# A two-layer mixture-of-experts kernel: the second convolution's slope and clamp taken for two pairs of rows at once, its normalisations moved from VectorE to ScalarE, and a conversion of indices left out

## Chip, cores, metric

The kernel runs as one launch on one core of a Trainium2 chip. The metric is device time in microseconds. Three runs of the kernel before gave 1647.82 us (median), from 1646.19 to 1648.3.

## What is computed

The input is 16 images of 128 channels and 24x24 pixels. The reference, cut to its frame:

```
x = x + L0_conv(ln_c(x))                  # depthwise 7x7
t = to_tokens(x); t = t + L0_ffn(ln_t(t)) # 8 experts, the best 2 per token, silu
x = from_tokens(t)
x = x + L1_conv(ln_c(x))                  # up 2x by a separable filter, bias, slope 0.2, gain, clamp, down 2x
t = to_tokens(x); t = t + L1_ffn(ln_t(t)) # 8 experts, the best 2 per token, silu gate
```

with `ln` = (v - mean) / sqrt(var + eps) over the 128 channels, and in `L1_conv`

```
y = up(x) + bias
y = where(y >= 0, y, 0.2 * y) * sqrt(2)
y = clip(y, -256, 256)
out = down(y)
```

## The kernel before

The program is a row of stages, with a barrier between them: `conv0_phase`, `route0_phase` (normalise, choose experts, scatter each token's row to its experts' regions), `expert_phase` for layer 0, `conv1_phase`, `expert_phase` for layer 1, `combine_phase`. The change lies in `conv1_phase`, and in one line of `route_pick` (L522), which `route0_phase` also calls.

`conv1_phase` (L1010) does the second convolution and, on its results, the routing of layer 1. The images go in four groups of four (`IMAGE_GROUPS`, `IG`). A tile holds the pixels of five image rows (120, the last of an image 96) on the partitions and 4 images x 128 channels = 512 columns. Each group has five tiles, q = 0 to 4, so there are 20 in all.

The upsampled image has 58 rows, taken as 29 pairs p per group (`PAIRS`). For one pair TensorE's `up` (L1112) multiplies one or two tiles by filter matrices, in three products of split values each, into one of two accumulators `ps_y`. ScalarE's `copy_y` (L1168) copies it into the ring `a`, which has two places. VectorE's `leaky` (L1218) does the slope (a SCALAR_TENSOR_TENSOR, max of 0.2a and a) into the ring `c` of ten places, then the clamp (a TENSOR_SCALAR in place). TensorE's `down` (L1126), eight steps later (`LAG`), multiplies `c` by the downsampling matrices into one or two of three accumulators `ps_z`.

All engines walk through the same steps n = 0 to 28 of a group (`turns`, L1055), and each has its own `step(it, n)` that says what it does at n, in a fixed order. The work on a tile hangs on such steps as well:

- before the convolution, for tile q: VectorE adds up statistics at step 5q-8 (`norm_measure`, L399), ScalarE takes the root at 5q-6, VectorE takes the reciprocal and applies the norm at 5q-5 (`norm_scale` and `normalise`, L1204: four TENSOR_SCALAR of 128 columns each, in `norm_apply`, L427), ScalarE rounds to the high part at 5q-4 (`high_x`), VectorE makes the low part at 5q-3 (`low_x`), and `up` reads both from 5q on;
- after it, with s the step of the tile's last `down`: VectorE adds the result to `x` and measures it at s+1 (`sum_z`, L1229), the root is at s+2, VectorE applies the second norm at s+3 (`route_normalise`, L472: the copy of the `dest` numbers, then `norm_apply`), ScalarE copies the rows and TensorE turns the tile at s+4 (`route_turn`, L492, at the end of its step), `route_logits` is at s+7, VectorE's `route_pick` at s+7 (best two, and L535 turns their indices from integers into floats before the comparison at L536), `route_ranks` on TensorE at s+9, and `route_place` at s+9, after which GpSimd scatters the tile with eight indirect DMAs (`route_scatter`, L586).

s is 17, 22, 27 for q = 0, 1, 2, and 3 and 7 of the group after for q = 3 and 4, so steps 0 to 13 hold more of this work than steps 14 to 28. GpSimd also adds the experts' answers to `x` (L1005, L1007) ahead of `norm_measure`. Each engine runs its own queue in order: an instruction that waits holds all behind it.

The two norms as they are applied, and the slope and clamp of one pair:

```
nc.vector.tensor_scalar(out[:, t, :], x[:, t, :], m.mv[0:px, t, 0:1], m.rstd[0:px, t:t + 1], ALU.subtract, ALU.mult)   # L431, t = 0 to 3
nc.vector.scalar_tensor_tensor(c[0:PPX, p % R, :], a[0:PPX, p % 2, :], 0.2, a[0:PPX, p % 2, :], ALU.mult, ALU.max)     # L1223
nc.vector.tensor_scalar(c[0:PPX, p % R, :], c[0:PPX, p % R, :], clamp, -clamp, ALU.min, ALU.max)                      # L1226
```

## Time and profile before

| | us |
|---|---|
| median of three runs | 1647.82 |
| span of the profiled execution | 1726.5 |
| of it `conv1_phase`, about 885 to 1385 | 500 |
| VectorE busy in these 500 | 375.0 |
| TensorE busy in these 500 | 372.9 |
| ScalarE busy in these 500 | 167.9 |

The profile is of one execution, whose own time the profile gives as its span, from the first instruction to the last, 1726.5 us; nothing else of it is on record. It is 78.7 us longer than the median of the runs. Times in rows are us from the start of the span. A group of rows gives busy time and the mean of one instruction, then the idle time just before them on their engine and what ended it.

### The profile page before, as it was taken

The page shows a single profiled execution, that of the slowest core. Times are in us where ns is not written, and L with a number is a line of the kernel's source. Part 1 is how long each engine was busy: PE and PEld are TensorE (multiplying, and loading weights), DVE is VectorE, ACT ScalarE, POOL GpSimd, SP SyncE. Part 2 cuts the span into 40 slices and gives each one's busy share as a digit, 9 for nine tenths or more (in the row PEclk, how much of TensorE's full clock was granted, in tenths as well). Part 3 has the DMA queues.
Part 4 walks back from the last instruction along what each step waited for, and adds up shares of the span by engine and source line. Part 5 has one row for each costly group of instructions (what it writes and reads, how often), then busy time and mean ns, then how long its engine had stood idle before and what let it go on. Part 6 is the DMA issues. An engine that isn't in the chain of part 4 may idle for free. (4 is left out here: it accounts for less than half of the span.)

```text
span 1726.5 us, 31708 instructions
## 1 busy us (share of the span) xinstructions
PE 1207.4 (70%) x6568; PEld 956.4 (55%) x6569; DVE 1106.1 (64%) x4125; ACT 587.5 (34%) x1099; POOL 699.3 (41%) x680
## 2 busy tenths in 40 slices
PE   4799903223222999999946979889797089999940
PEld 4799902212122999998934545455454067777730
DVE  7677704434345666666648688787876467777754
ACT  4233303323231444444432234334344134444320
POOL 0100005565574444444434045345554535555530
PEclk9899955555555999999976989989898589999975
DMA  4033297121111222222232011121011122222239
GB/s 200 22 107 106 64 121 273 53 58 55 39 44 46 66 62 62 62 63 60 62 128 79 1 46 51 28 58 42 26 32 31 40 73 74 75 79 71 73 103 261
DMA packets 139200, 129.26 MB, mean 75 GB/s; under 512 B 56291, under 2 KB 119012, under 8 KB 138214
## 3 DMA queue, kind: packets, MB, share of 16 engines
q1 hardware_dynamic: 89396, 79.76, 16.9%
q0 software_dynamic: 19968, 39.44, 7.0%
q10 hardware_dynamic: 29778, 9.45, 2.7%
q14 instruction: 41, 0.34, 0.1%
q8 instruction: 17, 0.28, 0.1%
HBM read 78.66 MB, written 50.99 MB: 75 GB/s over the span
## 5 line engine op out<-in xcount | busy, mean ns | idle before, releaser
L594 POOL DMA_INDIRECT routed<-r_xn,r_slot x320 | 333.3, 1042 | 346.6 <-DVEq L583 233.9
L823 POOL DMA_INDIRECT answers<-e_y,e_dest x304 | 291.1, 958 | 347.1 <-ACT e_y L922 272.9
L972 DVE COPY e_ht<-e_ps_ht 128x512 f32<-128x512 f32 (+1 forms) x304 | 169.5, 558 | 180.9 <-PE e_ps_ht L859 156.7
L867 PE MATMUL e_ps_y<-w,e_ht 128*128 x1824 | 258.6, 278 | 13.4 <-DVE e_ht L972 7.4
L867 PEld LDWEIGHTS e_ps_y<-w,e_ht 128*128 128x128 f32 x1824 | 228.6, 192 | 20.1 <-issue 18.8
L1135 PE MATMUL c_pz<-c_c,down 116*120 116x512 f32 (+1 forms) x392 | 199.7, 627 | 0.0
L922 ACT ACTIVATE e_y<-e_ps_y,e_weight 128x128 f32<-128x128 f32 x304 | 111.8, 368 | 217.7 <-issue 117.9
L859 PE MATMUL e_ps_ht<-ident,e_h 128*128 128x128 f32 x912 | 150.8, 274 | 6.0 <-DVE e_h L958 5.5
L849 PE MATMUL e_ps_h<-w1h,e_xl 128*128 x308 | 150.9, 490 | 1.1 <-issue 0.7
L1109 PE MATMUL c_py<-c_xh,gl 121*116 121x512 f32 (+1 forms) x196 | 124.1, 633 | 39.1 <-DVE c_xl L1215 27.1
L859 PEld LDWEIGHTS e_ps_ht<-ident,e_h 128*128 128x128 f32 x912 | 115.4, 141 | 56.0 <-DVE e_h L958 10.7
L557 PE MATMUL r_ps_rank<-r_picked,before 120*120 120x32 bf16 (+1 forms) x40 | 9.9, 248 | 177.7 <-DVEq L539 150.1
L842 PE MATMUL e_ps_x<-ident,e_xg 128*128 128x128 f32 x310 | 86.0, 277 | 67.3 <-DMA e_xg<-routed 67.3
L1171 ACT ACTIVATE c_a<-c_py 116x512 f32<-116x512 f32 x116 | 69.0, 595 | 184.9 <-PE c_py L1109 159.0
L851 PE MATMUL e_ps_h<-w1h,e_xh 128*128 x308 | 123.5, 401 | 0.0
L850 PE MATMUL e_ps_h<-w1l,e_xh 128*128 x308 | 122.8, 399 | 0.0
L1223 DVE SCALAR_TENSOR_TENSOR c_c<-c_a 116x512 f32<-116x512 f32 x116 | 86.9, 749 | 52.1 <-ACT c_a L1171 41.1
L917 ACT ACTIVATE e_h<-e_ps_h 128x512 f32<-128x512 f32 x154 | 92.0, 597 | 61.1 <-PE e_ps_h L851 60.5
L557 PEld LDWEIGHTS r_ps_rank<-r_picked,before 120*120 120x120 bf16 (+1 forms) x40 | 6.1, 152 | 186.3 <-DVEq L539 155.3
L498 PE MATMUL r_ps_t<-ident,r_xn 120*128 120x120 f32 (+1 forms) x160 | 35.0, 362 | 95.3 <-DVE r_xn L431 83.3
L1135 PEld LDWEIGHTS c_pz<-c_c,down 116*120 116x120 f32 (+1 forms) x392 | 70.2, 187 | 52.5 <-issue 43.6
L950 DVE TENSOR_TENSOR e_xl<-e_ps_x,e_xh 128x128 fp32r<-128x128 f32 x310 | 90.3, 291 | 10.7
(134 smaller groups left out, 2445.4 us busy)
## 6 DMA issues: line engine op xcount, KB each, us to landing
e_xg<-routed SPq DMA_DIRECT2D x318, 66.0 KB
answers<-answers SPq DMA_DIRECT2D x32, 480.0 KB
c_w<-in_w SPq DMA_DIRECT2D x32, 448.0 KB
c_x<-in_xh SPq DMA_DIRECT2D x4, 1536.0 KB
routed<-r_xn,r_slot POOLq DMA_INDIRECT x320
answers<-e_y,e_dest POOLq DMA_INDIRECT x304
x<-x SPq DMA_DIRECT2D x96, 48.0 KB
w1l<-in_w SPq DMA_DIRECT2D x2, 2048.0 KB, 10.3
```

The lines of the kernel that those rows point to most:

```text
L594: ro.nc.gpsimd.indirect_dma_start(ro.xs, bass.IndirectOffsetOnAxis(ap=ro.slot[0:px, q, c:c + 1], axis=0), ro.xn[0:px, q, k, t, :], None).t ...
L823: nc.gpsimd.indirect_dma_start(ys, bass.IndirectOffsetOnAxis(ap=dest[:, s:s + 1], axis=0), y[:, s, :], None).then_inc(stored[s], 16)
L849: nc.tensor.matmul(ps_h[i][:], xl[:, i, :], wt.w1h[:, bass.ds(w, FF)], start=True, stop=False)
L850: nc.tensor.matmul(ps_h[i][:], xh[:, i, :], wt.w1l[:, bass.ds(w, FF)], start=False, stop=False)
L851: nc.tensor.matmul(ps_h[i][:], xh[:, i, :], wt.w1h[:, bass.ds(w, FF)], start=False, stop=True).then_inc(h_ready, 1)
L859: ins = nc.tensor.transpose(ps_ht[s % 2][:, c * P:(c + 1) * P], h[:, s % 2, c * P:(c + 1) * P], r.ident[:])
L867: ins = nc.tensor.matmul(ps_y[s % 2][:, 0:P], ht[:, s % 2, c * P:(c + 1) * P], wt.w2[:, bass.ds(w + c * P, P)], start=c == 0, stop=c == ch ...
L917: nc.scalar.activation(h[:, i, :], ps_h[i][:], ACT.Silu).then_inc(hid_ready, 1)
L922: nc.scalar.activation(y[:, s % U, :], ps_y[s % 2][:, 0:P], ACT.Copy, scale=weight[:, s % U:s % U + 1]).then_inc(y_ready, 1)
L972: nc.vector.tensor_copy(ht[:, s % 2, :], ps_ht[s % 2][:, 0:HID]).then_inc(ht_ready, 1)
L1109: ins = nc.tensor.matmul(out, w[0:k, wcols], v, start=start and n == 0, stop=stop and n == 2)
L1135: ins = nc.tensor.matmul(ps_z[q % 3][0:rows, :], r.down[0:PPX, m * TPX:m * TPX + rows], c[0:PPX, p % R, :], start=p == ROWS * q, stop=p == ...
```

## The change

- `a` becomes a ring of three places of two pairs each. `copy_y` still copies one pair; `leaky` runs once for two pairs (14 times a group, and once for pair 28 alone), with 1024 columns in each of its two instructions. TensorE's `down` waits for the batch of its pair.
- Both norms are applied by ScalarE. VectorE makes `shift` = -mean x rstd after the reciprocal (`norm_shift`, one instruction of 4 columns), and ScalarE does four ACTIVATE of 128 columns with scale `rstd` and bias `shift` (`norm_apply_by_act`). The steps stay, so ScalarE waits, within the same step, for what VectorE does at it. The copy of `dest` stays on VectorE. `route0_phase` keeps its norm on VectorE.
- `route_pick` compares the integer indices directly; the conversion at L535 and one wait go, in both routing stages.
- The table's scratch tile `passed` shares the place of `a`.

```
-        a, c = sb("a", [P, 2, NC]), sb("c", [P, R, NC])
+        R, ARING = 10, 3
+        BATCHES = (PAIRS + 1) // 2
+        batch_of = lambda b: range(2 * b, min(2 * b + 2, PAIRS))
+        a, c = sb("a", [P, ARING, 2, NC]), sb("c", [P, R, NC])
...
+def norm_shift(m, dve, ig, q):
+    px = pixels(q)
+    m.nc.vector.scalar_tensor_tensor(m.shift[0:px], m.mv[0:px, :, 0], -1.0, m.rstd[0:px], ALU.mult, ALU.mult
+                                     ).then_inc(m.shifted, 1)
+
+def norm_apply_by_act(m, act, ig, q, out, x):
+    px = pixels(q)
+    need(act, m.shifted, QT * ig + q + 1, m.act_beat)
+    for t in range(IG):
+        ins = m.nc.scalar.activation(out[:, t, :], x[:, t, :], ACT.Identity, bias=m.shift[0:px, t:t + 1],
+                                     scale=m.rstd[0:px, t:t + 1])
+    ins.then_inc(m.applied, 1)
...
-    ch.after(nc.vector.tensor_copy(ro.at[0:px].rearrange("p (t k) -> p t k", k=2), ro.top_at[0:px, :, 0:2]))
-    ch.after(nc.vector.tensor_tensor(ro.onehot[0:px].rearrange("p t k e -> p (t k) e"), ro.r.iota8[0:px],
-                                     ro.at[0:px].unsqueeze(2).to_broadcast([px, CHOICES, EXPERTS]), ALU.is_equal))
+    ch.after(nc.vector.tensor_tensor(ro.onehot[0:px], ro.r.iota8[0:px].rearrange("p (t k) e -> p t k e", k=2),
+                                     ro.top_at[0:px, :, 0:2].unsqueeze(3).to_broadcast([px, IG, 2, EXPERTS]), ALU.is_equal))
...
             def down(ig, p):
-                need(pe, y_clip, PAIRS * ig + p + 1)
+                need(pe, y_clip, BATCHES * ig + p // 2 + 1)
...
             def copy_y(ig, p):
                 need(act, y_raw, PAIRS * ig + p + 1)
-                need(act, y_leaky, PAIRS * ig + last_user(p, 2, PAIRS) + 1)
-                nc.scalar.activation(a[0:PPX, p % 2, :], ps_y[p % 2][0:PPX, :], ACT.Copy).then_inc(y_copied, 1)
+                need(act, y_leaky, BATCHES * ig + last_user(p // 2, ARING, BATCHES) + 1)
+                nc.scalar.activation(a[0:PPX, p // 2 % ARING, p % 2, :], ps_y[p % 2][0:PPX, :], ACT.Copy).then_inc(y_copied, 1)
...
                     route_copy_turned(ro, act, ig, q)
+                for ig, q in due(it, n, SCALE):
+                    normalise(ig, q)
+                for ig, q in due(it, n, after(3)):
+                    route_normalise_by_act(ro, act, ig, q)
                 for ig, q in due(it, n, after(8)):
                     route_exponent(ro, act, ig, q)
...
-            def leaky(ig, p):
+            def leaky(ig, b):
+                i, clamp, ps = BATCHES * ig + b, 256.0 / GAIN, batch_of(b)
+                need(dve, y_copied, PAIRS * ig + ps[-1] + 1)
+                need(dve, down_done, PAIRS * ig + max(last_user(p, R, PAIRS) for p in ps) + 1)
+                out = c[0:PPX, ps[0] % R:ps[0] % R + len(ps), :]
+                raw = a[0:PPX, b % ARING, 0:len(ps), :]
+                nc.vector.scalar_tensor_tensor(out, raw, 0.2, raw, ALU.mult, ALU.max).then_inc(y_leaky, 1)
                 need(dve, y_leaky, i + 1)
+                nc.vector.tensor_scalar(out, out, clamp, -clamp, ALU.min, ALU.max).then_inc(y_clip, 1)
...
                 for ig, p in pair(it, n):
-                    leaky(ig, p)
+                    if p == batch_of(p // 2)[-1]:
+                        leaky(ig, p // 2)
                 for ig, q in due(it, n, SCALE):
                     norm_scale(lnc, dve, ig, q)
-                    normalise(ig, q)
+                    norm_shift(lnc, dve, ig, q)
                 for ig, q in due(it, n, after(3)):
                     norm_scale(ro.norm, dve, ig, q)
-                    route_normalise(ro, dve, ig, q)
+                    norm_shift(ro.norm, dve, ig, q)
+                    route_dest(ro, dve, ig, q)
```

VectorE's queue at step 5 of a group, in the loop over groups (`c_c` and `c_a` are the rings `c` and `a`, `lnc` the norm ahead of the convolution; REGISTER_ALU and ISA rows only set addresses and counts), before:

```order
L105 REGISTER_ALU x2
L1223 SCALAR_TENSOR_TENSOR c_c<-c_a 116x512
L1226 TENSOR_SCALAR c_c<-c_c 116x512
L424 RECIPROCAL lnc_rstd<-lnc_rstd 120x4
L105 REGISTER_ALU
L431 TENSOR_SCALAR c_xf<-x,lnc_mv,lnc_rstd 120x128 x4
L529 MAX r_top<-r_ps_l 120x8 x4
```

and with the change:

```order
L105 REGISTER_ALU x2
L1264 SCALAR_TENSOR_TENSOR c_c<-c_a 116x1024
L105 REGISTER_ALU
L1266 TENSOR_SCALAR c_c<-c_c 116x1024
L424 RECIPROCAL lnc_rstd<-lnc_rstd 120x4
L105 REGISTER_ALU
L439 SCALAR_TENSOR_TENSOR lnc_shift<-lnc_mv,lnc_rstd 120x4
L562 MAX r_top<-r_ps_l 120x8 x4
```

The four operations of the norm have become one of 4 columns, the slope and clamp of pairs 4 and 5 stand together (there is none at step 4), and `route_pick` follows directly.

ScalarE's queue at steps 24 and 25 of the first group (`c_py` is `ps_y`, `ln` the second norm, `r_ex` the weights' exponential), before:

```order
L1171 ACTIVATE c_a<-c_py 116x512
L416 ACTIVATE ln_rstd<-ln_rstd 120x4
L1171 ACTIVATE c_a<-c_py 116x512
L1166 ACTIVATE c_xh<-c_xf 120x512
L548 ACT_TABLE_LOAD
L548 ACTIVATE r_ex<-r_gap 120x4
```

and with the change:

```order
L1214 ACTIVATE c_a<-c_py 116x512
L416 ACTIVATE ln_rstd<-ln_rstd 120x4
L448 ACTIVATE c_xf<-x,lnc_shift,lnc_rstd 120x128 x4
L1214 ACTIVATE c_a<-c_py 116x512
L1209 ACTIVATE c_xh<-c_xf 120x512
L448 ACTIVATE r_xn<-x,ln_shift,ln_rstd 120x128 x4
L580 ACT_TABLE_LOAD
L580 ACTIVATE r_ex<-r_gap 120x4
```

The four ACTIVATE of the first norm, the first of which waits for VectorE's `shift`, now stand between the copies of pairs 24 and 25, and those of the second norm between pair 25's copy and the exponential. No table load is added: there are 49 in either program.

## Rows read from the trace of the kernel before

**Rows 1.** Span and mean clock of the core.
```profile
core 0: 1726.5 us, clock 0.833
```

**Rows 2.** Stretches of the convolution: length, busy us (instructions) of PE, PEld, DVE, ACT, POOL; PE clock.
```profile
907.40:950.60 43.20, 30.14 (x80) 19.45 (x81) 38.13 (x71) 9.71 (x19) 21.09 (x14) 0.70 0.27 73
950.60:997.00 46.40, 46.17 (x160) 26.73 (x160) 31.97 (x123) 14.05 (x28) 0.00 (x0) 1.00 0.00 1
997.00:1055.90 58.90, 46.20 (x159) 26.86 (x158) 50.24 (x192) 22.29 (x38) 32.02 (x30) 0.83 0.20 52
1055.90:1103.60 47.70, 47.16 (x173) 27.64 (x173) 38.53 (x147) 18.21 (x32) 21.11 (x20) 1.00 0.14 39
1103.60:1162.60 59.00, 43.98 (x159) 26.44 (x158) 48.92 (x188) 22.54 (x39) 32.05 (x30) 0.83 0.19 52
...
1210.20:1263.30 53.10, 42.72 (x159) 25.10 (x159) 46.75 (x184) 22.50 (x39) 29.70 (x28) 0.90 0.11 29
...
1310.20:1385.00 74.80, 22.51 (x98) 12.64 (x96) 40.38 (x185) 17.89 (x22) 43.48 (x39) 0.62 0.16 43
```

**Rows 3.** Timeline of PE in a clear stretch: start, length, first product of two steps.
```profile
951.75 0.80 PE L1109 MATMUL c_py<-c_xh,gl 120*116 120x512 f32 x1
...
954.87 0.80 PE L1109 MATMUL c_py<-c_xh,gl 120*116 120x512 f32 x1
```

**Rows 4.** Waits from 997 to 1055.9: us in total, times, longest.
```profile
PE r_ps_rank L557 <- DVEq L539: 5.7, 2, 3.1
PE r_ps_t L498 <- DVE r_xn L431: 4.8, 3, 2.1
...
DVE c_c L1223 <- ACT c_a L1171: 2.5, 4, 1.4
...
ACT r_xn L489 <- DVE r_xn L431: 8.2, 2, 5.0
```

**Rows 5.** Groups of instructions, 885 to 1385: busy us, mean ns of one; idle before.
```profile
L1223 DVE SCALAR_TENSOR_TENSOR c_c<-c_a 116x512 f32<-116x512 f32 x116 | 86.9, 749 | 52.1 <-ACT c_a L1171 41.1 <-issue 7.4 <-DVE r_slot L582 2.6
...
L1171 ACT ACTIVATE c_a<-c_py 116x512 f32<-116x512 f32 x116 | 69.0, 595 | 184.9 <-PE c_py L1109 159.0 <-remote 15.4 <-issue 7.4
L1226 DVE TENSOR_SCALAR c_c<-c_c 116x512 f32<-116x512 f32 x116 | 63.9, 551 | 4.6 <-DVE c_c L1223 0.7
...
L431 DVE TENSOR_SCALAR c_xf<-x,lnc_mv,lnc_rstd 120x128 f32<-120x128 f32 (+3 forms) x80 | 25.7, 399 | 1.1 <-issue 0.5
...
L431 DVE TENSOR_SCALAR r_xn<-x,ln_mv,ln_rstd 120x128 f32<-120x128 f32 (+3 forms) x80 | 24.1, 367 | 0.0
...
L535 DVE CAST r_at<-r_top_at 120x8 f32<-120x8 uint32 (+1 forms) x20 | 5.3, 264 | 3.7 <-issue 3.4 <-DVE r_top_at L532 0.3
```

**Rows 6.** The same view, whole span: two lengths of one VectorE operation on two sources.
```profile
L1215 DVE TENSOR_TENSOR c_xl<-c_xf,c_xh 120x512 fp32r<-120x512 f32 (+1 forms) x20 | 13.7, 686 | 0.7 <-ACT c_xh L1166 0.7
...
L1259 DVE TENSOR_TENSOR w1l<-w1l,w1h 128x4096 fp32r<-128x4096 f32 x1 | 4.4, 4405 | 0.0
```

**Rows 7.** The same view, whole span: ScalarE at 128, 512 and 4 columns.
```profile
L922 ACT ACTIVATE e_y<-e_ps_y,e_weight 128x128 f32<-128x128 f32 x304 | 111.8, 368 | 217.7 <-issue 117.9 <-PE e_ps_y L867 93.3 <-DMA routed<-blank 6.3
...
L489 ACT ACTIVATE r_xn<-r_xn 120x512 f32<-120x512 f32 (+1 forms) x40 | 25.2, 630 | 87.1 <-DVE r_xn L431 68.4 <-issue 18.8
...
L416 ACT ACTIVATE ln_rstd<-ln_rstd 120x4 f32<-120x4 f32 (+1 forms) x40 | 8.2, 204 | 106.5 <-DVE ln_rstd L409 91.5 <-issue 14.4
```

**Rows 8.** Timeline of the head, around 930.
```profile
927.12 5.88 DVE L1226 TENSOR_SCALAR c_c<-c_c 116x512 f32<-116x512 f32 x1
...
928.18 4.49 POOL L468 MEMSET r_xn<- 128x5280 f32 x1
```

**Rows 9.** Waits from 885 to 1385, one row of TensorE's.
```profile
PE c_py L1109 <- ACT c_a L1171: 12.0, 2, 7.8
```

**Rows 10.** The first routing stage, 240 to 510: the conversion, and GpSimd's wait for VectorE.
```profile
L535 DVE CAST r_at<-r_top_at 120x8 f32<-120x8 uint32 (+1 forms) x19 | 3.3, 174 | 27.7 <-remote 27.7
...
POOL routed L594 <- DVEq L583: 51.2, 8, 7.5
```

**Rows 11.** GpSimd's wait for VectorE in the convolution's end, 1308 to 1385.
```profile
POOL routed L594 <- DVEq L583: 26.9, 3, 20.4
```

More of the change, by code:

```diff
@@ L41 @@
 DEST, WEIGHT = P, P + 1
-NORM_STEPS, PICK_STEPS, PLACE_STEPS = 3, 6, 4
+NORM_STEPS, PICK_STEPS, PLACE_STEPS = 3, 5, 4
 CGS, CIN, RPAD = 4, 32, 32
@@ L393, in __init__ @@
         self.stats, self.mv = sb("stats", [P, IG, 6]), sb("mv", [P, IG, 2])
-        self.rstd = sb("rstd", [P, IG])
+        self.rstd, self.shift = sb("rstd", [P, IG]), sb("shift", [P, IG])
         self.chain, self.beat = sem(f"{name}_chain"), sem(f"{name}_beat")
-        self.var_ready, self.std_ready, self.applied = (sem(f"{name}_{n}") for n in ("var", "std", "applied"))
+        self.var_ready, self.std_ready, self.shifted, self.act_beat, self.applied = (sem(f"{name}_{n}") for n in ("var", "std", "shift", "act_beat", "applied"))
 def norm_measure(m, dve, ig, q, x):
@@ L469, in route_clear, with route_dest @@
     ro.nc.gpsimd.memset(ro.earlier[:], 0.0).then_inc(ro.cleared, 1)
-def route_normalise(ro, dve, ig, q):
+def route_dest(ro, dve, ig, q):
     px = pixels(q)
@@ L480, in route_normalise, with route_normalise_by_act @@
         ro.r.dest[0:px, bass.ds(QT * ig + q, 1), :].rearrange("p a (t k) -> p k (a t)", k=2))
+def route_normalise(ro, dve, ig, q):
+    px = pixels(q)
+    route_dest(ro, dve, ig, q)
     norm_apply(ro.norm, dve, ig, q, ro.xn[0:px, q, 0, :, 0:P],
                     ro.r.x[0:px, bass.ds(QT * ig + q, 1)].rearrange("p a t c -> p (a t) c"))
+def route_normalise_by_act(ro, act, ig, q):
+    px = pixels(q)
+    if isinstance(ig, int) and ig == 0 and q == 0:
+        act.wait_ge(ro.cleared, 2)
+    need(act, ro.scattered[q], 16 * CHOICES * ig)
+    norm_apply_by_act(ro.norm, act, ig, q, ro.xn[0:px, q, 0, :, 0:P],
+                      ro.r.x[0:px, bass.ds(QT * ig + q, 1)].rearrange("p a t c -> p (a t) c"))
 def route_copy_rows(ro, act, ig, q):
@@ L1159, in _, with normalise @@
             ins.then_inc(bias_high, 1)
+            def normalise(ig, q):
+                px = pixels(q)
+                need(act, xl_ready, QT * ig + last_user(q, 2, QT) + 1)
+                if isinstance(ig, int) and ig == 0 and q < 2:
+                    act.wait_ge(bias_split, 1)
+                x = r.x[0:px, bass.ds(QT * ig + q, 1)].rearrange("p a t c -> p (a t) c")
+                norm_apply_by_act(lnc, act, ig, q, xf[0:px, q % 2].rearrange("p (t c) -> p t c", c=P), x)
             def high_x(ig, q):
@@ L1202, in measure @@
                 norm_measure(lnc, dve, ig, q, r.x[0:pixels(q), bass.ds(g, 1)].rearrange("p a t c -> p (a t) c"))
-            def normalise(ig, q):
-                px = pixels(q)
-                need(dve, xl_ready, QT * ig + last_user(q, 2, QT) + 1)
-                if isinstance(ig, int) and ig == 0 and q < 2:
-                    dve.wait_ge(bias_split, 1)
-                x = r.x[0:px, bass.ds(QT * ig + q, 1)].rearrange("p a t c -> p (a t) c")
-                norm_apply(lnc, dve, ig, q, xf[0:px, q % 2].rearrange("p (t c) -> p t c", c=P), x)
             def low_x(ig, q):
@@ L1216, in low_x @@
                                         ).then_inc(xl_ready, 1)
-            def leaky(ig, p):
-                i, clamp = PAIRS * ig + p, 256.0 / GAIN
-                need(dve, y_copied, i + 1)
-                need(dve, down_done, PAIRS * ig + last_user(p, R, PAIRS) + 1)
-                nc.vector.scalar_tensor_tensor(c[0:PPX, p % R, :], a[0:PPX, p % 2, :], 0.2, a[0:PPX, p % 2, :],
-                                               ALU.mult, ALU.max).then_inc(y_leaky, 1)
+            def leaky(ig, b):
[5 more added lines that the diff above has]
+                nc.vector.scalar_tensor_tensor(out, raw, 0.2, raw, ALU.mult, ALU.max).then_inc(y_leaky, 1)
                 need(dve, y_leaky, i + 1)
-                nc.vector.tensor_scalar(c[0:PPX, p % R, :], c[0:PPX, p % R, :], clamp, -clamp, ALU.min, ALU.max
-                                        ).then_inc(y_clip, 1)
+                nc.vector.tensor_scalar(out, out, clamp, -clamp, ALU.min, ALU.max).then_inc(y_clip, 1)
             def sum_z(ig, q):
```

11 lines of the change are left out of this document (6 added, 5 removed).

## The prediction

> **What bounds the kernel now.** The profiled execution's span is 1726.5 us [rows 1], 78.7 us over the median of the runs, 1647.8. The trace doesn't say where the runs are quicker. I make the sum in microseconds of the profiled execution and take the same number off the median.
>
> I first cut the second convolution into stretches by what its steps hold [rows 2]. The reader is to compare TensorE's busy time with the length of each row. In the stretch from 1055.9 TensorE is busy for 47.16 of 47.70 us at full clock: these are steps 14 to 28 of a group, of which there are four, and the row from 950.6 shows a second. TensorE bounds them, and its products of two successive steps start 3.12 us apart [rows 3]. In the stretch from 997.0 (steps 0 to 13 of the second group) TensorE is busy for 46.20 of 58.90 us, and the mean of its granted clock falls to 0.83 (1.00 is 2.4 GHz, so some of it ran at the lower level, 1.2). VectorE is busy for 50.24 of them. The stretches from 1103.6 and 1210.2 are the same steps of the later groups, 59.0 and 53.1 us long. I call these the crowded stretches, and steps 14 to 28 the clear ones. The head from 907.4 has TensorE busy for 30.1 of 43.2 us and VectorE for 38.1.
>
> Next I read who waits in a crowded stretch [rows 4]. TensorE waits for VectorE's `route_pick` (5.7 us) and for its second norm (4.8 us). ScalarE waits 8.2 us for the same norm, once 5.0. VectorE waits for ScalarE's copies for 2.5 us of 58.9. So VectorE is late there, and TensorE and ScalarE wait for it. A microsecond taken from VectorE should shorten a crowded stretch by nearly one, down to what TensorE needs. Its busy time was least in the third, 42.7 us [rows 2], at a mean clock of 0.90. It can't do with much less.
>
> **The change part by part.**
>
> **Batches.** A pair costs 749 ns of slope and 551 ns of clamp on VectorE [rows 5], 1.30 us together. What 1024 columns cost, the trace doesn't show. Both ends: as much as one instruction of 512 (the batch halves the cost) and as much as two (nothing is gained). An operation on two sources goes from 686 ns at 512 columns to 4405 at 4096 [rows 6], 1.04 ns a column, so the slope of a batch is about 749 + 531 = 1280 ns. For the clamp I take the middle between 551 and 1102, 830 ns. A batch is then 2.11 us for 2.60, 0.49 saved. A crowded stretch has 15 pairs, 7.5 batches: 3.7 us.
>
> **Norms leave VectorE.** The 40 norms take 25.7 + 24.1 = 49.8 us of it [rows 5], 1.245 each. A crowded stretch has six, three of each kind: 7.5 us. Six `shift` come in; nothing like them stands there, and the nearest small instruction, the conversion of 8 columns, took 174 ns in the first routing stage [rows 10]: 1.0 us (the ends: nothing, and the 264 ns that the same conversion took here [rows 5], 1.6 us).
>
> **Conversion.** Three a crowded stretch at 264 ns [rows 5]: 0.8 us.
>
> VectorE thus loses 3.7 + 7.5 - 1.0 + 0.8 = 11.0 us in a crowded stretch.
>
> **Norms enter ScalarE.** ScalarE with 128 columns and one operand read from memory took 368 ns [rows 7]; the ends are 204 at 4 columns and 630 at 512. The new ones have two such operands; I take 368, so 1.47 us a tile for 1.245 on VectorE. The Trainium skill prices it higher: "ScalarE: Activation LUTs", What ACT_TABLE_LOAD costs, gives 186 ns plus 0.833 a column, about 93 for each pointer operand, and 93 of overlap with the next; as an estimate that is 479 ns alone, 386 from start to start, 1.6 us a tile. By that the sum would be some 2 us worse.
>
> The engine is idle enough (22.3 of 58.9 us busy), but it works in order, and the hop puts three things on the path from `shift` to TensorE's `route_turn` one step later: `shift` (0.17), the longer application (0.23), and, where the step also ends a batch, the longer slope and clamp (0.8). Of the five turns in a group, two come behind such a step: q = 1 (step 25, where TensorE's step has one part only) and q = 2 (step 1). So a crowded stretch pays three times 0.4 and once 0.8, 2.0 us. From 11.0 that leaves 9.0. VectorE is busy for 85% of a crowded stretch, and what it waits for isn't its own work; so I take 7.5 a stretch, 22.5 for three. The third would then be 45.6 us, above TensorE's 42.7.
>
> The same engine table holds for the norm: no table load is added, so that costs nothing.
>
> A rule speaks against this part. The row says: 368 ns four times on ScalarE is more than 1.245 us on VectorE. "ScalarE: Activation LUTs", Rules for kernel authors, in the Trainium skill says so in general: adding and multiplying belong on VectorE. By the rule alone 40 norms at 0.23 us more would make the kernel 9 us slower, 1657; by the rows the late engine is what counts, and it is VectorE.
>
> **Head.** TensorE waited 12.0 us in two pieces for the copies of pairs, once 7.8 [rows 9]. The long one comes from a clamp of 5.88 us: it started while GpSimd added answers, and ended with GpSimd's memset of 4.49 us [rows 8]; the copy needed a place in the ring `a`, or stood behind ScalarE's wait for the norm. The ring now has six places for two, and the norm's work that VectorE held back is on ScalarE. The memset will still hold VectorE. I take 9 of the 12.0 (ends 2 and 12).
>
> **Clear stretches.** VectorE was off the path there, so batches and norms give nothing. The cover is TensorE's own work, 47.16 of 47.70 us. The turn of q = 1 behind step 25 loses about 0.7 a group by the same hop: +2.8 us for four.
>
> **Start and end.** The first tile's norm stands alone on the path: 0.17 + 0.23 and a wait, +0.7 us. At the end GpSimd scatters tile after tile and waits 26.9 us for VectorE, 20.4 of them ahead of the last five tiles [rows 11]; the hop lengthens their chain, the conversion shortens it: 0.
>
> **First routing stage.** Only the conversion goes, 174 ns and its wait [rows 10], 20 times: 3.5 us at most. GpSimd waits for VectorE 8 times there (51.2 us); at other tiles it has work left over. With some give for the start: -2 us.
>
> **Sum:** -22.5 - 9 + 2.8 + 0.7 - 2 = -30.0 us. The profiled span would be 1696.5, the median 1617.8, say **1618**.
>
> **The rivals.**
>
> *ScalarE's order becomes the wait (slower).* ScalarE can't copy pair n+1 before VectorE's `shift` of step n and its own four ACTIVATE. TensorE has two accumulators, so a hold hurts beyond two steps, 6.2 us [rows 3]. Two copies (595 ns each [rows 5]) and 1.47 leave 3.5 us for the wait on VectorE. It decides if VectorE is later than that at these steps; it was, by up to 5.0 [rows 4]. Then VectorE in turn lacks copies, what it saved becomes idle time, and each of the 18 norms in crowded stretches adds its 1.47: +26.5 - 9 + 2.8 + 0.7 - 2 = +19.0, 1667. Against it: that lateness is what the change takes away, and part of the 5.0 was the norm itself.
> The rule quoted above would end on the same side, at 1657; its chance is within this rival's.
>
> *TensorE's floor.* VectorE's lateness feeds the idle of TensorE, which lowers its clock; with it gone, the crowded stretches drop to about 44 us, -15, -15 and -9, and the head gives all 12: 1726.5 - 51 + 1.5, about -49.5, 1598. For it: the third crowded stretch, with less from GpSimd, already stands at 53.1. Against: VectorE still has over 39 us of work there, and GpSimd still holds it up.
>
> *The freed time is idle.* Crowded stretches may be paced by the round trip (turn, logits, pick, ranks), in which VectorE's queue is one stop; or two places of a batch cost as much as two instructions. Then they give nothing or are eaten by the hop, and the head remains: -9 + 2.8 + 0.7 - 2, with 3 of loss in the crowded ones: -4.5, 1643. Against: VectorE's 2.5 us of waiting in 58.9.
>
> **How the numbers follow.** My case has 0.62, with times from 1603 to 1638: the batch at its ends moves it by 3 x 6, the head by 7. TensorE's floor has 0.13, idle time 0.13, ScalarE's order 0.12. About half of the third is within 0.2% (3.3 us, about what a measurement of this kernel can tell from no change). Faster: 0.62 + 0.13 + 0.07 = 0.82; same 0.06; slower 0.12. The range 1597 to 1643 takes in my case, the floor and the third, and leaves out the slower one.
>
> **What would show it.** Right: crowded stretches of about 51, 51 and 46 us with TensorE's clock nearer 1, a clamp of 1024 columns near 0.83 us and a slope near 1.28, ACTIVATE of the norms near 370 ns, the 12.0 us of TensorE's waiting in the head down to 3, clear stretches within 1 us. Wrong: crowded stretches near 59 with VectorE idle and ScalarE waiting for `shift` for over 3 us at a time, TensorE waiting for `c_a` in steps 0 to 13, or a batch that costs 2.6 us.

## The result, and the profile after

The changed kernel takes 1640.66 us (median of five runs, 1639.19 to 1643.57) where the kernel before takes 1647.82 in the same comparison: ratio 0.9955, 95% interval 0.9938 to 0.9971. It is faster by some 7 us; 30 were forecast.

First the span and the mean clock of the profiled execution:

```profile
core 0: 1641.8 us, clock 0.850
```

Against [rows 1] that is 84.7 us less, while the runs differ by 7. So most of the difference between the two profiles can't be the change. The execution that was profiled is here as long as its runs; that of before was 78.7 us longer than its own. A second profile of the kernel before was needed, and the first experiment below took one. All comparisons from here on are with that profile, called "again".

The stretches of the convolution in the changed kernel (columns as in [rows 2]; the head, the crowded stretch of the second group, a clear one, the crowded ones of the third and fourth):

```profile
858.70:899.70 41.00, 30.46 (x87) 19.18 (x87) 30.67 (x50) 14.82 (x31) 22.47 (x14) 0.74 0.27 72
945.90:997.10 51.20, 41.57 (x165) 25.26 (x164) 39.56 (x161) 29.69 (x61) 35.95 (x31) 0.93 0.22 59
997.10:1044.60 47.50, 46.39 (x171) 27.03 (x170) 33.06 (x115) 25.59 (x50) 23.39 (x21) 1.00 0.15 40
1044.60:1100.30 55.70, 43.17 (x163) 26.00 (x164) 39.69 (x161) 29.67 (x60) 34.14 (x30) 0.88 0.21 52
1147.70:1198.10 50.40, 41.75 (x164) 25.35 (x163) 37.69 (x161) 29.59 (x60) 33.60 (x31) 0.93 0.12 32
```

The same stretches of the kernel before, in the profile of "again":

```profile
859.00:901.50 42.50, 30.58 (x87) 19.36 (x87) 39.25 (x73) 10.22 (x19) 20.99 (x14) 0.76 0.26 72
947.30:999.80 52.50, 41.94 (x163) 25.10 (x162) 47.76 (x182) 21.00 (x37) 31.63 (x29) 0.90 0.21 55
999.80:1047.30 47.50, 46.89 (x175) 27.30 (x174) 41.06 (x158) 19.81 (x34) 23.69 (x21) 1.00 0.15 42
1047.30:1102.40 55.10, 41.83 (x160) 25.15 (x159) 47.27 (x182) 21.14 (x36) 31.58 (x29) 0.91 0.20 52
1150.00:1202.90 52.90, 42.76 (x161) 25.33 (x160) 47.20 (x196) 20.90 (x37) 28.64 (x27) 0.90 0.11 29
```

Read the third number behind the length, VectorE's busy time, and the fourth, ScalarE's. In the three crowded stretches VectorE does 116.9 us of work instead of 142.2, which is 25.3 less; ScalarE does 88.9 instead of 63.0, 25.9 more. Their length falls from 160.5 to 157.3. The change did what it says to the load of VectorE, and the stretches hardly noticed. Such a length is that of one execution: a kernel that differs from "again" only in the head (`clear_before`, below) has 165.1 in these three stretches, so a difference under 5 us there says little by itself.

What the new instructions cost (groups of the changed kernel, 835 to 1305; columns as in [rows 5]):

```profile
L1264 DVE SCALAR_TENSOR_TENSOR c_c<-c_a 116x1024 f32<-116x1024 f32 (+1 forms) x60 | 75.1, 1251 | 72.1 <-ACT c_a L1214 70.3 <-DVE r_slot L614 1.4 <-PE c_pz L1170 0.3
...
L1266 DVE TENSOR_SCALAR c_c<-c_c 116x1024 f32<-116x1024 f32 (+1 forms) x60 | 51.8, 863 | 2.1
...
L448 ACT ACTIVATE c_xf<-x,lnc_shift,lnc_rstd 120x128 f32<-120x128 f32 (+3 forms) x80 | 32.9, 482 | 29.4 <-DVE lnc_shift L439 27.7 <-issue 1.5
L448 ACT ACTIVATE r_xn<-x,ln_shift,ln_rstd 120x128 f32<-120x128 f32 (+3 forms) x80 | 32.8, 481 | 22.0 <-issue 12.9 <-DVE ln_shift L439 9.0
...
L439 DVE SCALAR_TENSOR_TENSOR lnc_shift<-lnc_mv,lnc_rstd 120x4 f32<-120x4 f32 (+1 forms) x20 | 4.3, 217 | 0.7
```

A batch takes 1.25 + 0.86 us in the mean, as forecast (1.28 + 0.83). Both means, like those of a single pair in [rows 5], take in instructions that stood for another engine (one clamp here took 6.14 us). The medians are 1.23 + 0.69 for a batch and 0.69 + 0.43 for a pair, so a batch that nothing holds up saves 0.32 us and not 0.49. An ACTIVATE of the norm takes 482 ns by itself, and the four of a tile 32.9 / 20 = 1.65 us together, because they overlap; 1.47 was forecast from 368 ns each. The Trainium skill's estimate in the prediction ("ScalarE: Activation LUTs", What ACT_TABLE_LOAD costs: 479 ns alone, 386 from start to start, 1.6 us a tile) agrees with both numbers. The idle time behind the second bar is the new thing: VectorE's slope now waits 70.3 us for ScalarE's copies ([rows 5]: 41.1; "again": 32.0), and ScalarE waits 27.7 us for `shift`.

That ScalarE waits for VectorE is not new, only the place is. Its waits in the convolution of "again" (859 to 1246.7: us in total, times, longest), and TensorE's at the turn:

```profile
ACT r_xn L489 <- DVE r_xn L431: 35.4, 15, 4.8
ACT c_xh L1166 <- DVE c_xf L431: 28.1, 11, 7.8
PE r_ps_t L498 <- DVE r_xn L431: 20.5, 11, 4.2
ACT ln_rstd L416 <- DVE ln_rstd L409: 18.3, 15, 2.5
```

and in the changed kernel (858.7 to 1242.4):

```profile
ACT c_xf L448 <- DVE lnc_shift L439: 27.2, 17, 3.2
PE r_ps_t L531 <- ACT r_xn L448: 25.4, 12, 5.3
ACT ln_rstd L416 <- DVE ln_rstd L409: 24.5, 13, 3.7
ACT lnc_rstd L416 <- DVE lnc_rstd L409: 13.5, 5, 8.0
ACT r_xn L448 <- DVE ln_shift L439: 4.2, 2, 2.4
```

With the smaller rows ScalarE stands for VectorE 88.8 us there and 69.4 here, and another 14.4 ahead of the norms for which the view names no releaser. What grew is VectorE's wait for copies, and TensorE's at the turn is no shorter for all that VectorE was relieved of.

### The profile page after: what moved, and what is told of

Its sections match the earlier page's. It is cut to its first block and busy times, and to the rows that moved or that the text cites. A ratio compares the mean times of both kernels' runs of the same rounds, so it can differ in the third digit from the quotient of the medians.

```text
span 1641.8 us, 31607 instructions
## 1 busy us (share of the span) xinstructions
PE 1189.9 (72%) x6568; PEld 950.5 (58%) x6569; DVE 1037.5 (63%) x3853; ACT 648.7 (40%) x1259; POOL 713.0 (43%) x680
## 5 line engine op out<-in xcount | busy, mean ns | idle before, releaser
L626 POOL DMA_INDIRECT routed<-r_xn,r_slot x320 | 341.3, 1067 | 262.0 <-DVEq L615 147.8
L1170 PE MATMUL c_pz<-c_c,down 116*120 116x512 f32 (+1 forms) x392 | 193.7, 610 | 0.0
L1144 PE MATMUL c_py<-c_xh,gl 121*116 121x512 f32 (+1 forms) x196 | 119.8, 611 | 38.1 <-DVE c_xl L1254 35.8
L1264 DVE SCALAR_TENSOR_TENSOR c_c<-c_a 116x1024 f32<-116x1024 f32 (+1 forms) x60 | 75.1, 1251 | 72.1 <-ACT c_a L1214 70.3
L531 PEld LDWEIGHTS r_ps_t<-ident,r_xn 120*128 120x128 f32 (+1 forms) x160 | 23.0, 189 | 149.7 <-issue 53.3
L874 PEld LDWEIGHTS e_ps_x<-ident,e_xg 128*128 128x128 f32 x310 | 44.0, 142 | 97.4 <-DMA e_xg<-routed 97.2
L1170 PEld LDWEIGHTS c_pz<-c_c,down 116*120 116x120 f32 (+1 forms) x392 | 68.6, 183 | 50.2 <-issue 42.2
L982 DVE TENSOR_TENSOR e_xl<-e_ps_x,e_xh 128x128 fp32r<-128x128 f32 x310 | 90.3, 291 | 10.7
```

The lines of the kernel that those rows point to most:

```text
L626: ro.nc.gpsimd.indirect_dma_start(ro.xs, bass.IndirectOffsetOnAxis(ap=ro.slot[0:px, q, c:c + 1], axis=0), ro.xn[0:px, q, k, t, :], None).t ...
L874: nc.tensor.transpose(ps_x[s % 2][:, 0:P], xg[:, s % U, 0:P], r.ident[:]).then_inc(x_turned, 1)
L1144: ins = nc.tensor.matmul(out, w[0:k, wcols], v, start=start and n == 0, stop=stop and n == 2)
L1170: ins = nc.tensor.matmul(ps_z[q % 3][0:rows, :], r.down[0:PPX, m * TPX:m * TPX + rows], c[0:PPX, p % R, :], start=p == ROWS * q, stop=p == ...
```

## The experiments

Each was compared with the kernel before on the same chip; times are medians. The runs of the kernel before gave 1649.6 us in the first comparison, 1648.0 in the second, 1650.3, 1646.6 and 1647.6 in the later ones.

### The kernel before once more, and the three parts alone

`again` is the kernel before unchanged.

> The kernel before, unchanged, with a new profile. Theory A (the profile of before was an ordinary one, and its stretches stand in every execution): span some 75 us over the median again, steps 0 to 13 of groups 1 to 3 again 59, 59 and 53 us long. Theory B (that one profiled execution was disturbed, the engines issued late in it): span within 8 us of the median, the first routing stage some 50 us shorter than in the profile of before, and the three stretches together 10 to 20 us shorter than 172. Time: 1648 by both, ratio 1.000.

Measured: 1650.69 us, ratio 1.0003 (0.9986 to 1.0019); span 1644.9. Theory B. The first routing stage in the profile that the prediction used, and in "again" (the same number of scatters, within the window's edges, in 275 and in 225 us):

```profile
250.00:525.00 275.00, 68.03 (x341) 56.80 (x341) 120.74 (x818) 84.35 (x119) 159.55 (x159) 0.50 0.29 87
```

```profile
250.00:475.00 225.00, 68.05 (x341) 56.81 (x341) 132.73 (x831) 84.23 (x119) 159.87 (x152) 0.50 0.35 106
```

The waits of that stage in the profile that the prediction used, 240 to 540, show what stretched it:

```profile
ACT r_ex L548 <- remote: 44.5, 5, 10.4
DVE r_at L535 <- remote: 27.7, 6, 5.6
DVE r_top L529 <- remote: 24.0, 7, 5.6
```

These waits have no instruction of the program behind them ("remote" is the view's word for that). "Again" and the changed kernel have no such row in the whole span. With them the routing stage ended 49 us later (first product of the experts at 549.3 instead of 500.3), and the three crowded stretches were 171 us long instead of 160.5. What caused them in that one execution is not known.

`batch_only` keeps the norms and the conversion as they were:

```
-                leaky(ig, p)
+                if p == batch_of(p // 2)[-1]:
+                    leaky(ig, p // 2)
```

with the ring `a`, its waits and the slope as in the change.

> The batches of two pairs alone; the norms stay on VectorE, the conversion stays. By the terms of the prediction: three stretches at 3.7 and most of the head's 9, 15 to 20 us faster, 1630 (ratio 0.990). By theory B (the stretches were never as long as the profile of before shows, and VectorE not as late): 0 to 6 us faster, 1642 to 1648. By the rival that two places of a batch give nothing: 1648.

Measured: 1638.51 us, ratio 0.9925 (0.9899 to 0.9951), 11 us faster. That is more than theory B's 0 to 6 and less than the terms' 15 to 20. In its profile the three crowded stretches are 154.0 us long, 6.5 less than in "again".

`norms_only` moves both norms to ScalarE, and the rest stays:

```
-                    normalise(ig, q)
+                    norm_shift(lnc, dve, ig, q)
...
-                    route_normalise(ro, dve, ig, q)
+                    norm_shift(ro.norm, dve, ig, q)
+                    route_dest(ro, dve, ig, q)
```

with `norm_apply_by_act` on ScalarE as in the change.

> Both norms on ScalarE as scale and shift, pairs one by one, the conversion stays. By the terms of the prediction: three stretches at 6.5 less 2 for the hop, 2.8 lost in the clear ones, 0.7 at the start, part of the head's 9: 10 to 14 us faster, 1636. By the rival that ScalarE's order becomes the wait: 10 to 20 us slower, 1658 to 1668. By theory B: between 5 us slower and 3 us faster.

Measured: 1666.48 us, ratio 1.0108 (1.0086 to 1.0130), 17 us slower. This is the rival's side, within the 1658 to 1668 expected of it. (That the prediction's rival also gave 1667 is chance: its sum was for the whole change, with 26.5 lost in the crowded stretches and 9 gained in the head. Here the crowded stretches grow by 11.3 to 171.8, the clear ones from 184.7 to 191.2, and the end from 66.8 to 70.3.) Its waits in the convolution, 858.1 to 1262.4:

```profile
DVE c_c L1260 <- ACT c_a L1212: 92.5, 45, 3.9
ACT c_xf L448 <- DVE lnc_shift L439: 36.9, 18, 5.4
...
ACT r_xn L448 <- DVE ln_shift L439: 9.7, 6, 2.0
```

against 30.7 us of the first kind in "again". ScalarE stands for VectorE's `shift`, and behind it stands the copy of the next pair, for which VectorE then waits. TensorE's granted clock in the three crowded stretches is lower here, 0.82, 0.80 and 0.81 against 0.90, 0.91 and 0.90 in "again"; what part of the 17 us is due to that was not tried.

`conv_only` takes the conversion out and leaves the rest:

```
-    ch.after(nc.vector.tensor_copy(ro.at[0:px].rearrange("p (t k) -> p t k", k=2), ro.top_at[0:px, :, 0:2]))
```

> The conversion of indices alone goes, 40 small instructions of VectorE in the two routing stages. By the terms of the prediction: 0.8 a stretch and 2 in the first routing stage, 4 us faster, 1643.5 (ratio 0.9973). If GpSimd sets the length of the first routing stage and VectorE is not late in the second: 0 to 1 us, ratio 1.000.

Measured: 1646.76 us, ratio 0.9981 (0.9968 to 0.9995), 3 us. None of it comes from the first routing stage: its scatters run from 273.9 to 488.4 us, and from 274.7 to 488.9 in "again". VectorE doesn't set the length there; GpSimd is busy for 159.9 of the 225 us above.

### Parts taken out of the change

`no_norms` is the change with both norms back on VectorE, `norm_l_back` and `norm_r_back` with one of them. For the router's:

```
-                for ig, q in due(it, n, after(3)):
-                    route_normalise_by_act(ro, act, ig, q)
...
-                    norm_shift(ro.norm, dve, ig, q)
-                    route_dest(ro, dve, ig, q)
+                    route_normalise(ro, dve, ig, q)
```

> The change with both norms back on VectorE: batches and the removed conversion. Theory C (the parts alone add up, and the norms on ScalarE are a loss in the change as well): 11 for the batches and 3 for the conversion, 14 us faster than before, 1635 (ratio 0.991), some 5 us faster than the change. Rival D (with batches, VectorE is still late enough that the norms on ScalarE pay): 1643 to 1646, slower than the change.

Measured: 1628.21 us, ratio 0.9888 (0.9867 to 0.9908). Theory C in its sign: without the norms on ScalarE the change gains 20 us instead of 7.

> The change with the convolution's norm (into xf) back on VectorE; the router's norm stays on ScalarE. If the two norms cost alike: about 1638. If what costs is that TensorE's turn stands right behind the router's norm, while the convolution's norm has a step of slack to high_x: nothing gained over the change, 1640 to 1641.

Measured: 1645.01 us, ratio 0.9970 (0.9955 to 0.9985). Its twelve runs lie in two groups, 1636.6 to 1640.0 and 1644.7 to 1647.2; the memset of the next part is a likely reason, not a shown one, since the only profile is of a run of the lower group.

> The change with the router's norm (into xn) back on VectorE; the convolution's norm stays on ScalarE. If the two norms cost alike: about 1638. If what costs is the router's norm ahead of the turn: 1635, all of the loss regained.

Measured: 1629.94 us, ratio 0.9882 (0.9864 to 0.9900). So the loss lies with the router's norm, and the convolution's costs nothing that the runs can tell, though ScalarE waits for its `shift` too:

```profile
ACT c_xf L448 <- DVE lnc_shift L439: 25.4, 14, 4.2
```

(`norm_r_back`, 857 to 1236). In `norm_l_back` the like wait for the router's is this (858 to 1240):

```profile
ACT r_xn L448 <- DVE ln_shift L439: 29.5, 10, 6.3
```

Two waits of like length, and only one is paid for. A likely reason is what stands behind them: behind the convolution's norm a step passes before `high_x` needs it, behind the router's stand TensorE's turn, ScalarE's copy of the rows and, at the end, the scatters. No run shows it, and a run below with a later turn speaks against the turn. Between the profiles of `no_norms` and `norm_l_back` the crowded stretches grow from 153.0 to 158.6 us, the clear ones from 184.0 to 186.6, and the end from 65.6 to 68.6.

`norms_ring` is `norms_only` with six places for single pairs:

```
-        R, AR = 10, 2
+        R, AR = 10, 6
```

> Both norms on ScalarE, pairs one by one, as in norms_only, but with six places in the ring a instead of two. In norms_only ScalarE's copies waited for a place behind VectorE's slope (11.4 us in the convolution), and VectorE then for copies. If the two places are what made norms_only 18 us slower: 1648 to 1655. If it is the waits for shift and for the root in ScalarE's own order: 1662 to 1667, as norms_only.

Measured: 1664.59 us, ratio 1.0100 (1.0083 to 1.0117). The ring was not the reason. The six places only move the loss: the clear stretches fall from 191.2 to 184.4 us, the crowded ones grow from 171.8 to 178.7.

### The head: a memset that holds VectorE

`batch_only` and `no_norms` differ by the conversion alone, which runs only behind the head; yet steps 0 to 13 of the first group took 41.5 and 34.8 us. The timeline of VectorE and GpSimd (start, length) in `batch_only`:

```profile
876.86 2.03 POOL L1040 TENSOR_TENSOR x<-x,answers 120x512 f32<-120x512 f32 x1 [0.18 <-POOL x L1038]
877.80 6.11 DVE L1263 TENSOR_SCALAR c_c<-c_c 116x1024 f32<-116x1024 f32 x1
878.84 4.49 POOL L485 MEMSET r_xn<- 128x5280 f32 x1
```

and in `no_norms`:

```profile
880.00 4.50 POOL L485 MEMSET r_xn<- 128x5280 f32 x1
880.25 4.30 DVE L409 TENSOR_SCALAR lnc_rstd<-lnc_mv 120x4 f32<-120x4 f32 x1
880.33 4.23 DVE L1260 SCALAR_TENSOR_TENSOR c_c<-c_a 116x1024 f32<-116x1024 f32 x1
```

In both, what VectorE has begun ends with GpSimd's memset. Here a clamp (median 0.69 us) stands for 6.11, first for GpSimd's addition and then for the memset; there an addition on 4 columns stands for 4.30 and, in its shadow, a slope. The memset starts 1.2 us apart in the two profiles and catches different instructions. The Trainium skill says of the port that these two engines share that it is held for a whole instruction while the other stands still ("SBUF — State Buffer", SBUF: two separate sides); these rows agree. Moving the memset takes it out of the head:

```
             nc.gpsimd.memset(xf[:], 0.0).then_inc(xf_clear, 1)
+            route_clear(ro, pool)
...
                 add(n // QT, n % QT)
-            route_clear(ro, pool)
```

> The kernel before with GpSimd's two memsets of the router (4.5 us) moved ahead of its first additions, into its wait for answers (5.33 us long), where VectorE has other work than operations that the memset held up in the head. Theory E (the memset that falls on VectorE's clamp, norm or slope costs the head 6 to 8 us, or little where it falls on other instructions; this is the head's loss that I put down to the ring and to the norm): steps 0 to 13 of the first group go from 42.5 to 34 to 36 us, 1641, ratio 0.996. Rival (the head waits for its two places of the ring and for the norm): 0 to 2 us.

Measured: 1642.47 us, ratio 0.9955 (0.9938 to 0.9971), head 37.7 us, a little over the 34 to 36 expected.

> The change with the memsets moved in the same way. Theory E: steps 0 to 13 of the first group from 41.0 to 34 to 36 us, 1634, ratio 0.992. Rival: 1640.

Measured: 1634.02 us, ratio 0.9917 (0.9895 to 0.9939), head 33.4 us.

> Batches and removed conversion, norms on VectorE, memsets moved. Theory E: the profile of no_norms shows a head of 34.8 us, in which the memset fell on other instructions; so most of its runs have no loss in the head, and 0 to 3 us are left: 1625 to 1628. What is then between this and clear_after, 7 to 9 us, is the price of the norms on ScalarE with no difference in the head. If the norms' price were all in the head: the same time as clear_after.

Measured: 1626.47 us, ratio 0.9856 (0.9836 to 0.9877), head 34.1 us; its four runs lie within 1.3 us. Those of `clear_after` still spread from 1633.1 to 1642.1, so the memset was not the only cause of scatter.

> As clear_no_norms, but pairs one by one with six places in the ring a. If the batch itself (fewer and longer instructions of VectorE, 60 x 0.49 us) is the gain: as clear_before less 3 for the conversion, 1638. If the deeper ring is the gain: 1626 to 1630.

Measured: 1636.97 us, ratio 0.9921 (0.9903 to 0.9939).

The first three times are theory E's, and the last is on the side of the batch itself (1638 expected). With the memset out of the way the parts can be priced on one chip: deeper ring and conversion 1642.5 to 1637.0, -5.5 us; batches 1637.0 to 1626.5, -10.5; norms on ScalarE 1626.5 to 1634.0, +7.5. The sum, -8.5, is the change (-7.2 with the memset where it was). These are differences of medians of four to seven runs; by the ratios the batches give 10.7 and the norms take 10.

Where the 7.5 arise is shown only in part by the profiles of these two kernels. From `clear_no_norms` to `clear_after` VectorE's work in the crowded stretches falls from 138.7 to 115.6 us, and their length from 156.8 to 155.2; the clear ones grow from 184.0 to 185.4, the start (experts' first product to the first copy) from 357.6 to 358.7, the end from 65.6 to 68.7. With the head (34.1 to 33.4) that makes 3.3. Most of the rest of the 7.5 lies where the two programs are the same: 1.1 ahead of layer 0's experts, and 2.9 behind the convolution's stage, which is 327.2 to 331.6 us long over all profiles from "again" on, with either kind of norm. So in the crowded stretches the norms cost about as much as they free; the loss that comes back in each such pair of profiles (this one, `no_norms` and `norm_l_back`, the late ones below) is 1.4 to 2.6 us in the clear stretches and about 3 at the end. TensorE's granted clock in the crowded stretches doesn't tell the two apart (0.90, 0.88, 0.90 without the norms on ScalarE and 0.90, 0.88, 0.93 with them).

### Does VectorE's load set the crowded stretches?

VectorE had lost 25 us there for 3. `no_clamp` is `clear_before` without the clamp, which the reference has: it takes load away and gives none to another engine:

```
-                need(pe, y_clip, PAIRS * ig + p + 1)
+                need(pe, y_leaky, PAIRS * ig + p + 1)
...
-                nc.vector.tensor_scalar(c[0:PPX, p % R, :], c[0:PPX, p % R, :], clamp, -clamp, ALU.min, ALU.max
-                                        ).then_inc(y_clip, 1)
```

> clear_before without the clamp of the pairs (left out of the computation; TensorE waits for the slope instead). VectorE loses 15 x 0.45 to 0.55 us in a crowded stretch, 7 to 8 us, and nothing is put on another engine. The prediction's step (a microsecond taken from VectorE shortens a crowded stretch by nearly one): 7 us in each of three, 1620 to 1623. Theory G (only what stands in a tile's chain counts, one clamp of a step at each of the three turns and ranks): 1 to 3 us in each, 1632 to 1639.

Measured: 1611.56 us, ratio 0.9783 (0.9765 to 0.9801), 31 us under `clear_before` by the medians (28 by the ratios). That is far from theory G's 1632 to 1639, and 8 us beyond the 1620 to 1623 of the other side, as the head (37.7 to 32.2) and the clear stretches (184.4 to 181.4) became shorter too. The crowded stretches:

```profile
936.20:980.60 44.40, 40.19 (x164) 24.60 (x164) 39.17 (x179) 21.02 (x37) 33.25 (x29) 0.96 0.22 56
1026.70:1077.60 50.90, 41.75 (x164) 25.29 (x163) 41.72 (x175) 21.13 (x36) 33.45 (x29) 0.93 0.21 54
1123.80:1169.90 46.10, 41.42 (x166) 25.83 (x164) 40.45 (x181) 20.95 (x37) 31.40 (x28) 0.93 0.12 32
```

Together 141.4 us with 121.3 of VectorE's work. `clear_before` has 165.1 with 145.1 in them, and "again" 160.5 with 142.2: 19 to 24 us shorter for 21 to 24 us of work. A microsecond taken from VectorE, with nothing put elsewhere, is worth 0.9 to 1.0. (The clamp is also one instruction less between a pair's copy and its `down`; this run doesn't tell the two apart.)

Theory G was also tried from its own side, on `clear_no_norms`: TensorE's turn, with ScalarE's copy of the turned tile, one step later (`late_no_norms`), the same on the change (`late_after`), and the ranks and places one step later as well (`late2_no_norms`):

```
-                for ig, q in due(it, n, after(4)):
+                for ig, q in due(it, n, after(5)):
                     route_turn(ro, pe, ig, q)
```

> clear_no_norms with TensorE's turn and ScalarE's copy of the turned tile one step later, all else alike. Theory G (the crowded stretches are long because the chain of one tile, pair's copy, slope, scale, norm, turn, has one step to run in, and TensorE stands at the turn for 20.0 us in the three groups): most of the 20.0 us goes, 10 to 15 us faster than clear_no_norms, 1612 to 1617. Theory H (the work of the engines sets the length; the wait only moves to the next place): 1624 to 1628.

Measured: 1629.37 us, ratio 0.9884 (0.9863 to 0.9905): nothing gained. TensorE's waits of `clear_no_norms`, 938 to 1230:

```profile
PE r_ps_t L531 <- DVE r_xn L431: 20.0, 9, 4.2
...
PE r_ps_rank L589 <- DVEq L571: 7.8, 5, 5.8
```

and of `late_no_norms`, 940 to 1235:

```profile
PE r_ps_rank L589 <- DVEq L571: 15.1, 6, 6.1
...
PE r_ps_l L550 <- ACT r_xnt L540: 9.7, 8, 4.4
...
PE r_ps_t L531 <- DVE r_xn L431: 1.9, 2, 1.3
```

Of the 20.0 us at the turn 1.9 are left, and 17.0 came back at the next two places (7.3 and 9.7).

> clear_after with the same delay of the turn. If the norms on ScalarE cost because TensorE stands at the turn right behind the longer norm (23.9 us in the three groups): the loss of 7.5 us goes too, within 3 us of late_no_norms, 1612 to 1620. If they cost in ScalarE's own order and at the end: 7 to 8 us over late_no_norms.

Measured: 1634.66 us, ratio 0.9934 (0.9915 to 0.9952), 5.3 us over `late_no_norms`. So with a step of slack at the turn most of the 7.5 us are still lost, and the turn is not where. The end holds 2.9 (69.4 against 66.5), where a later turn helps nobody; for the rest these two profiles can't be set side by side, as the execution profiled of `late_after` was the faster by 1.9 us.

> late_no_norms with the ranks on TensorE and the places on VectorE one step later as well. Theory G: TensorE's 7.8 us at the ranks go, and one step at the end is added (2 to 3 us): 2 to 5 us faster than late_no_norms. Theory H: 2 to 3 us slower.

Measured: 1620.31 us, ratio 0.9840 (0.9824 to 0.9856), 9 us under `late_no_norms`. Theory G's side, and more than its 2 to 5: with both places moved the chain does yield: the crowded stretches are 148.2 us long, against 159.4 in `late_no_norms`. Against `clear_no_norms` it is 3 us by the ratios. This computes the whole reference and beats both kernels.

### What the norms cost on ScalarE

Two kernels put on `clear_before` one half each of what the norms do to ScalarE. `wait_act` makes it wait where the norms would, and `work_act` does as many instructions of the same form on a constant:

```
+            def wait(m, ig, q):
+                need(act, m.shifted, QT * ig + q + 1, m.act_beat)
```

```
+                for t in range(IG):
+                    ins = nc.scalar.activation(spare[0:px, i, t, :], r.ident[0:px, :], ACT.Identity,
+                                               bias=r.ident[0:px, 0:1], scale=r.ident[0:px, 1:2])
```

> clear_before (1642.5), in which ScalarE at the places of the two norms waits for VectorE's reciprocal and does nothing; the norms stay on VectorE. The norms on ScalarE gave VectorE relief (by no_clamp some 18 us for 35 us of it) and still cost 18 alone, so something costs about 36. If that is ScalarE's wait for VectorE in its order, with the copies of the next pairs behind it: 1660 to 1678. If it is the length of the eight ACTIVATE: 1642 to 1647.

Measured: 1654.64 us, ratio 1.0045 (1.0027 to 1.0063), 12 us over `clear_before` by the medians (15 by the ratios), and below the 1660 to 1678 expected.

> clear_before, in which ScalarE at the same places does eight ACTIVATE of 128 columns with two pointer operands on a constant, for nobody, without waiting for VectorE; the norms stay on VectorE. If their length is the price: 1660 to 1678. If the wait is: 1642 to 1650.

Measured: 1642.75 us, ratio 0.9971 (0.9958 to 0.9985), within 3 us of `clear_before`. Its instructions, 835 to 1310, and ScalarE's new waits in `wait_act`, 940 to 1250:

```profile
L1168 ACT ACTIVATE c_spare<-ident 120x128 f32<-120x128 f32 (+1 forms) x160 | 65.3, 482 | 0.0
```

```profile
ACT L549 <- DVEq L1254: 26.4, 9, 4.7
...
ACT c_a L1175 <- DVEq L1250: 11.1, 6, 4.4
ACT c_a L1175 <- DVEq L1254: 8.7, 3, 2.9
ACT L549 <- DVEq L1250: 4.3, 3, 1.4
```

65.3 us of work on ScalarE that waits for nobody cost 0 to 3 us; 50.5 us of new standing for VectorE cost 12 to 15, with no work at all. Part of the 50.5 replaces waits that `clear_before` (938 to 1240) has at the copy of the rows and at `high_x`: 32.2 and 13.6 us there, 11.3 and 3.2 here. So a wait in ScalarE's order is a price, and the length of the instructions by itself is not. But neither reaches the 36 us in the expectation (what VectorE's relief should have given plus what `norms_only` lost). Wait and work one behind the other, with the turn, the copies and the end behind both, were not run apart from the norms themselves. And in the changed kernel, as its rows show, ScalarE stands for VectorE no longer in all than before the change. How the rest divides stays open.

## Why the prediction was wrong, by its steps

**"I ... take the same number off the median": failed.** The 78.7 us between span and runs were noted and thought to be harmless. They were stalls of that one execution, and some lay in the stretches that the sum was made on: crowded 171 us, 160.5 in "again".

**"A microsecond taken from VectorE should shorten a crowded stretch by nearly one": held**, but only where the work disappears. `no_clamp` shows 0.9 to 1.0.

**Batches: the total held, the place only in part.** 3.7 us in each of three stretches make 11.1; 10.5 were measured with the memset out of the way, 11 in `batch_only`. Both mean durations came within 4% of the forecast. But the crowded stretches gave 6.5 from "again" to `batch_only`, and 2.2 from `clear_ring` to `clear_no_norms` (159.0 to 156.8). In `batch_only` slope and clamp do take 9.5 us less there (49.2 to 39.7), while `low_x` goes from 6.2 to 11.1, so VectorE's work falls by 5.3. Of the 10.5, by the same two profiles, 3.6 came in the head and 4.0 behind the convolution's stage, which the batches don't touch. That the sum came out is luck in part.

**Conversion: about right in the convolution** (0.8 a stretch, 2.4; measured 3 in all), and nothing where 2 were forecast in the first routing stage, whose length VectorE doesn't set.

**"So a crowded stretch pays three times 0.4 and once 0.8, 2.0 us" for the norms' hop: the step that failed.** It priced a `shift` and a longer application as if they began at once, and longer instructions by themselves cost nearly nothing (`work_act`); it put at nothing that ScalarE must stand for VectorE ahead of them, with the copies of pairs behind. With the norms on ScalarE the three stretches were to be 13.5 us shorter (7.5 - 1.0 - 2.0 each). They were 1.6 shorter with batches, for 23.1 us less work on VectorE; at no_clamp's 0.9 that work was worth 21, so by this estimate the hop ate some 19 in three stretches, give or take the 5 us that such lengths differ by, where 6 were forecast. Over the whole kernel the norms made it 7.5 us slower behind batches, and 17 alone. The prediction had this as its slower rival at 0.12: ScalarE's order becomes the wait, VectorE's saving becomes idle time. The second half is in the rows: VectorE's waits for copies go from 30.7 us in "again" to 70.3. The first half is shown as a price only by `wait_act` (12 to 15), and what makes the whole loss stays open. The prediction argued against it that VectorE's lateness "is what the change takes away"; in the changed kernel VectorE has 18% less work in these stretches, and ScalarE still waits for its `shift` for 36.7 us over the convolution (27.7 and 9.0 in the groups above).

**Head: 9 forecast, 1.5 in the profiles.** The clamp behind the memset was seen [rows 8], but the gain was ascribed to the ring and the norm. The memset decides most of it (41.0 to 33.4 from the changed kernel to `clear_after`), and the ring does not keep it off VectorE.

**Clear stretches, start, end.** Forecast +2.8, +0.7, 0. From "again" to the changed kernel: 184.7 to 185.4, +0.7; start 0; the end (last copy to the experts' first product) 66.8 to 68.6, +1.8, where the router's norm stands in the chain of the last tiles.

**"The freed time is idle", 1643,** is the number nearest to the result, and its mechanism holds in part: the batches gain, but what the norms free on VectorE does become idle time, and more than that is lost. The Trainium skill's rule that adding and multiplying belong on VectorE ("ScalarE: Activation LUTs", Rules for kernel authors) came out on the right side of this part; its reason there, time per element, is not the one found here.

What batches do for the norms was not seen ahead either: alone the norms cost 17, behind batches 7.5. VectorE then needs a copy only every second step, and waited for copies 70.3 us instead of 92.5. That this is the reason is not shown; no run isolates it.

## What to carry to other kernels

Moving work off the late engine onto one that must wait for it in its own order did not pay here, even where the late engine sets the pace. Price the instruction's wait first, with what stands behind it, and its duration second: here a like wait stood ahead of both norms, nearly all of the loss came with one of them, and only taking each out showed which. Deleting or merging work on the late engine had no such price. And where a profiled execution is longer than the runs, find out in which stretches before summing terms on it: a second profile of the same kernel moved 10 us of the stretches on which everything here rested.

## What was not expected of the hardware

- Work on ScalarE that nobody waits for is nearly free here: 65.3 us of it cost 0 to 3 us of 1642.
- One memset of 4.5 us on GpSimd, put some 39 us earlier into a wait for a transfer, is worth 6 to 8 us (`clear_before`, `clear_after`), since the VectorE instruction that it catches stands for it: 6.11 us for a clamp with a median of 0.69.
- The same program showed waits of up to 10.4 us with no instruction of its own behind them in one execution, 49 us in one stage, and none in the next.
